# A selective-scan tower on one core: x and delta projections issued ahead of ScalarE through five PSUM banks, gate projections last

## Chip, cores and metric

The kernel runs on one core of a Trainium2 chip. The metric is the device time of one execution in microseconds (us): the median of several, lower is better.

## What is computed

2048 tokens are embedded (width 192) and go through three selective-scan (Mamba) layers, and then through one mixture-of-experts block with attention. The change lies in the three scan layers. Two of them (layers 0 and 1 below) have 16 states and a rank-12 step projection, the third (layer 2) has 64 states and a rank-1 step. Cut to what matters, a layer is:

```
def _mamba_block(x, in_proj_w, conv_w, conv_b, x_proj_w, dt_proj_w, dt_proj_b, A_log, D, out_proj_w):
    xz = x @ in_proj_w
    xr, res = jnp.split(xz, 2, axis=-1)
    xc = conv_general_dilated(xr, conv_w, ...)          # 4 taps, each channel for itself
    xr = jax.nn.silu(xc + conv_b)
    A = -jnp.exp(A_log)
    x_dbl = xr @ x_proj_w
    dt, Bm, Cm = jnp.split(x_dbl, [DT_RANK, DT_RANK + D_STATE], axis=-1)
    delta = jax.nn.softplus(dt @ dt_proj_w + dt_proj_b)
    y = _selective_scan(xr, delta, A, Bm, Cm, D)        # h = exp(delta*A) h + delta*B*u;  y = C h + D u
    return y * jax.nn.silu(res) @ out_proj_w
```

The layer computes on 384 inner channels (3 groups of 128 partitions, index `j` or `m`) and 2048 time steps (4 chunks of 512, index `c`), all in float32.

## The kernel before

One instruction stream is written out by hand for each engine, and semaphores tie the streams together; the order in the code is the order of issue. Each layer has a norm, then a **prelude** that makes everything the scan needs, then the scan loop over pairs of states, then the output projection. The scan loop of a layer starts only when its prelude is done. The prelude of a layer, engine by engine:

- **TensorE (PE)** makes the inner inputs (`project`, L1094, 12 groups through banks 0 to 2), then goes through the chunks (loop at L1118). For each chunk it does the **x projection** (L1127; in layer 2 also L1133 for the one step row, into bank 3), which needs the activated inputs `u` of the chunk; its results lie in bank 4 or 5. Then come the three **delta projections** of the chunk (L1143, in layer 2 L1145) with the step rows that ScalarE has copied out. They use banks 6 and 7 in turn, so each waits until ScalarE has read the one before the last (`s_dt_x`). The **gate projections** (`project_gate`, L1094) of chunk 0 stand behind chunk 1, those of chunks 1 to 3 behind the loop. Then come the transposes of B (L1157) and of delta times u (L1167), and then the scan (from L1198).
- **ScalarE (ACT)** copies the inner inputs out (`take_xr`, L571), applies Silu after the convolution (`silu_u`, L577), and goes through the chunks: it copies the projected rows (L604, layer 2 L607), in chunks 0 and 1 also does `silu_u` of chunks 2 and 3, and takes Relu and Abs of each delta projection (L614, L615: six instructions a chunk). Softplus is max(x,0) + ln(1 + exp(-|x|)): `log_exp` does Exp (L583) and Ln (L586) for two chunks at once, each behind a table load. Behind chunk 1 stand `log_exp((0, 1))` and the gate of chunk 0 (`take_gate`, L592, again behind a table load); behind chunk 3 come the Exp of A (L620), `log_exp((2, 3))` and the gates of chunks 1 to 3. Then B is copied (L628, L630), the first half of the transposed products (L634), and the first products with B (L641), with which the scan starts. L634 waits for delta of all chunks (`s_delta`).
- **VectorE (DVE)** does the convolution (`convolve`, L813 and L817), in layer 2 copies the B and C rows (`take_bc`, L823), and finishes delta (`log1p`, L831 to L833, and L850 for chunks 2 and 3).
- **GpSimd (POOL)** adds the Exp to the Relu in chunks 0 and 1 (L463) and multiplies delta by u (L466).
- **SyncE (SP)** stores the C rows and delta and loads them back in the forms in which the scan wants them, and loads the next layer's weights when `s_gate_in` says that all gates are projected.

The banks in use are given by two lines, the table and the place where the delta bank is chosen:

```
GATE_BANKS = (0, 0, 3, 0)
act.activation(delta[:, j, ck(c)], bn(6 + item % 2), ACT.Relu, bias=vec_sb[:, 2, k, j:j + 1])
```

## Time and profile before

| | us |
|---|---|
| median of 3 runs | 2874.75 |
| lowest and highest | 2872.55, 2877.49 |
| the profiled execution: its own time | 2875.9 |
| the profiled execution: its span, first to last instruction | 2873.9 |

### The profile page before, as it was taken

How to read it: one execution, taken by the hardware profiler on the slowest of the kernel's cores; microseconds unless marked ns; L12 is line 12 of the kernel's file. 1: busy time of each engine (PE TensorE's matmuls, PEld its weight loads, DVE VectorE, ACT ScalarE, POOL GpSimd, SP SyncE). 2: the span in 40 equal slices, each digit the busy share in tenths (PEclk: the TensorE clock that was granted, in tenths of full speed). 3: DMA queues.
4: the chain of work that ended last, by engine and by line, in shares of the span. 5: the costliest groups of instructions: out<-in, count | busy, mean ns of one | idle time of the engine just before them, and what ended most of it. 6: DMA issues, size and time to landing. Idle time of an engine off the chain costs nothing.

```text
span 2873.9 us, 42845 instructions
## 1 busy us (share of the span) xinstructions
PE 2469.2 (86%) x11706; PEld 1072.1 (37%) x11706; DVE 2247.9 (78%) x2618; ACT 2046.1 (71%) x3303; POOL 1527.1 (53%) x841
## 2 busy tenths in 40 slices
PE   5888988889898888888888888885599989999998
PEld 2244432444433444444444444433232222222233
DVE  3689967799855899999999999956278878888421
ACT  1799955899726999999999999912326556566720
POOL 2289951599802899999999999930400000000000
PEclk9799998899998999999999999985769999999999
DMA  3212100322102111211211111120230010000000
GB/s 54 57 51 69 44 19 0 95 59 58 28 0 62 44 37 37 56 36 37 59 37 37 37 33 37 37 45 0 87 111 6 12 28 6 12 7 0 1 0 22
DMA packets 64881, 104.53 MB, mean 36 GB/s; under 512 B 15852, under 2 KB 23023, under 8 KB 64688
## 3 DMA queue, kind: packets, MB, share of 16 engines
q1 hardware_dynamic: 62320, 95.47, 12.6%
q0 software_dynamic: 2464, 7.87, 1.4%
q8 instruction: 48, 0.79, 0.1%
q14 instruction: 49, 0.40, 0.0%
HBM read 77.20 MB, written 16.52 MB: 33 GB/s over the span
## 4 chain that ended last, share of the span: by engine, by line
PE 48%; ACT 22%; DVE 13%; issue 11%; DMA 2%; SPq 1%; ACTq 1%; DVEq 1%; POOL 0%; POOLq 0%
ACT region L641 11%; PE bank L1198 8%; ACT weights L665 7%; DVE region L892 7%; PE bank L1311 6%; PE bank L1182 6%; PE bank L1340 5%; PE bank L1324 5%; PE bank L1215 2%; PE bank L1094 2%; PE bank L1430 2%; PE bank L1381 1%; PE bank L1127 1%; DVE region L817 1%; DMA spare<-c_row 1%
## 5 line engine op out<-in xcount | busy, mean ns | idle before, releaser
L495 POOL TENSOR_TENSOR region<-region,c_row 128x1024 f32<-128x1024 f32 x576 | 1250.5, 2212 | 52.4 <-DVE region L892 51.2
L892 DVE TENSOR_TENSOR_SCAN region<-weights,state,bank 128x512 f32<-128x512 f32 x864 | 1028.6, 1259 | 23.8 <-PE bank L1198 21.5
L641 ACT ACTIVATE region<-scratch,spare 128x384 f32<-128x384 f32 x1344 | 793.8, 606 | 11.4 <-PE bank L1198 10.9
L1198 PE MATMUL bank<-ident,region 128*128 128x128 f32 x4608 | 641.5, 283 | 156.8 <-ACT region L641 142.2
L1198 PEld LDWEIGHTS bank<-ident,region 128*128 128x128 f32 x4608 | 501.9, 143 | 641.9 <-DVE region L892 469.6
L1182 PE MATMUL bank<-region,fold 128*64 128x512 f32 x2304 | 633.6, 630 | 29.3 <-DVE region L858 26.5
L973 DVE TENSOR_REDUCE max_part<-bank 128x1 f32<-128x512 f32 x768 | 478.2, 683 | 128.8 <-PE bank L1311 128.6
L725 ACT ACTIVATE scratch<-bank 128x1024 f32<-128x1024 f32 x384 | 373.1, 1021 | 229.6 <-PE bank L1340 229.4
L665 ACT ACTIVATE weights<-scratch,a 128x512 f32<-128x512 f32 x576 | 412.5, 716 | 11.6 <-DVE region L892 11.4
L665 ACT ACTIVATE weights<-spare,a 128x512 f32<-128x512 f32 x576 | 409.6, 711 | 3.4 <-DVE region L892 3.3
L892 DVE TENSOR_TENSOR_SCAN region<-weights,bank 128x512 f32<-128x512 f32 x288 | 328.1, 1202 | 29.1 <-PE bank L1198 22.1
L1311 PE MATMUL bank<-region,spare 96*128 96x512 bf16 x512 | 193.6, 427 | 38.5 <-DMA spare<-qk_parts 34.2
L326 POOL DMA_DIRECT2D spare<-qk_parts x8 | 5.5, 682 | 415.9 <-ACT scratch L725 415.9
L1324 PE MATMUL bank<-scratch,region 128*32 128x512 f32 x1536 | 204.1, 608 | 0.4 <-ACT scratch L725 0.4
L1182 PEld LDWEIGHTS bank<-region,fold 128*64 128x64 f32 x2304 | 115.9, 136 | 141.9 <-issue 90.5
L1340 PE MATMUL bank<-spare,region 99*128 (+1 forms) x512 | 156.0, 391 | 14.3 <-DMA spare<-c_row 12.1
L475 POOL TENSOR_TENSOR region<-scratch,spare 128x384 f32<-128x384 f32 x192 | 163.8, 854 | 5.3 <-ACT scratch L634 5.3
L463 POOL TENSOR_TENSOR region<-region,scratch 128x1536 f32<-128x1536 f32 x6 | 20.5, 3444 | 262.4 <-ACT scratch L583 262.4
L1094 PE MATMUL bank<-region,weights 96*128 96x512 f32 x288 | 140.1, 647 | 0.2 <-ACT region L592 0.2
L1311 PEld LDWEIGHTS bank<-region,spare 96*128 (+1 forms) x512 | 43.6, 102 | 189.5 <-DVE max_part L973 115.1
L1311 PE MATMUL bank<-scratch,spare 96*128 96x512 bf16 x256 | 89.0, 393 | 6.2 <-DMA spare<-qk_parts 3.4
L1094 PEld LDWEIGHTS bank<-region,weights 96*128 96x128 f32 x288 | 59.3, 209 | 84.6 <-issue 82.1
(198 smaller groups left out, 1818.3 us busy)
## 6 DMA issues: line engine op xcount, KB each, us to landing
c_row<-c_rows SPq DMA_DIRECT2D x384, 128.0 KB, 2.9
spare<-region SPq DMA_DIRECT2D x12, 384.0 KB, 6.3
scratch<-region SPq DMA_DIRECT2D x12, 384.0 KB, 6.8
delta_rows<-region SPq DMA_DIRECT2D x6, 768.0 KB, 4.1
spare<-delta_rows SPq DMA_DIRECT2D x6, 768.0 KB, 8.7
scratch<-delta_rows SPq DMA_DIRECT2D x6, 768.0 KB, 8.5
qk_parts<-scratch SPq DMA_DIRECT2D x12, 384.0 KB
qk_parts<-region SPq DMA_DIRECT2D x12, 384.0 KB
```

What stands on the lines that cost most here:

```text
L495: pool.tensor_tensor(group[:, :, 0:CK], group[:, :, 1:CK + 1], c_row[:, i, :].unsqueeze(1).broadcast_to([P, 2, CK]), ALU.mult).then_inc(s_ ...
L641: act.activation(bu_t[:, i, b, :, m, :], dtu_t[:, 4 * c + b], ACT.Copy, scale=b_t[:, bass.ds(s * 2 + ((4 * c + b) * n + 2 * i + m), 1)]).t ...
L665: act.activation(a_slot[:, (UNITS * i + u_) % A_SLOTS, :], d_rep[c % 2][:, u_, :], ACT.Exp, scale=a_sb[k][:, u_, bass.ds(s + i, 1)]).then_ ...
L725: act.activation(p_slot[:, 2 * (kt % 2) + half], bank[:, 2 * half:2 * half + 2, :], ACT.Exp).then_inc(f_p, 1)
L892: dve.tensor_tensor_scan(h_slot[:, NJ * i + j, half, 1:CK + 1], a_slot[:, (UNITS * i + u_) % A_SLOTS, :], bn(BU_BANK + (UNITS * i + u_) % ...
L973: dve.tensor_reduce(max_part[:, m // 4, m % 4:m % 4 + 1], bank[:, 5 + m % MAX_RING, :], AX_X, ALU.max).then_inc(f_mred, 1)
L1094: ins = pe.matmul(bn(b), w_in_sb[:, i, m * P:(m + 1) * P], xn[:, i, ck(c)], start=i == 0, stop=i == 1)
L1182: ins = pe.matmul(bank[D64 * half:D64 * half + D64, j, :], fold[:], h_slot[:, NJ * i + j, half, 0:CK], start=first, stop=last, tile_positi ...
L1198: ins = pe.transpose(bank[:, BU_BANK + (UNITS * i + u_) % BU_BANKS, b * P:(b + 1) * P], bu_t[:, i, b, u_].rearrange("p n d -> p (n d)"), i ...
L1311: pe.matmul(bank[:, 5 + m % MAX_RING, :], q_stack[0:KR, q_cols(c, head, P, qt * P)], k_stack[g % 2][0:KR, head, r * CK:(r + 1) * CK], star ...
L1324: ins = pe.matmul(bank[32 * h:32 * h + 32, 4, :], v_sb[:, kt, HG * g + h, :], p_slot[:, 2 * (kt % 2) + h // 2, h % 2, :], start=kt == 0, s ...
L1340: ins = pe.matmul(bank[:, h, :], k_stack[g % 2][0:KR + 3, h, kt * P:(kt + 1) * P], q_stack[0:KR + 3, q_cols(c, h, CK)], start=True, stop=True)
```

## The change

PE's loop over chunks is cut into `project_x(c)` and `project_dt(c)`, and put in the order x0 x1 dt0 x2 dt1 x3 dt2 dt3. All four gate projections come behind it. The delta projections go through five banks (6, 7, 0, 1, 2) instead of two, so a delta projection waits for the fifth before it. The gate of chunk 0 moves to banks 3 to 5; chunk 1's gate (banks 0 to 2) now waits until ScalarE has read every delta projection, and the gates of chunks 2 and 3 until it has taken the gate two before.

On ScalarE the rows of chunk c+1 are copied before the Relu and Abs of chunk c; `log_exp((0, 1))` stands before the Relu and Abs of chunk 2; all gates are taken last. VectorE in layer 2 copies B and C rows of chunks 0 and 1 between convolutions.

```
--- before.py
+++ after.py
@@ -43,7 +43,8 @@
 LAG = 3
 ACT_PARTS = 7
 OUT_BANKS = ((3, 4), (5, 6), (0, 1), (2, 7))
-GATE_BANKS = (0, 0, 3, 0)
+GATE_BANKS = (3, 0, 3, 0)
+DT_BANKS = (6, 7, 0, 1, 2)
 
 
 E = 4
@@ -591,35 +592,45 @@
                     for m in range(NJ):
                         act.activation(gate[:, m, ck(c)], bn(GATE_BANKS[c] + m), ACT.Silu).then_inc(s_gate, 1)
 
+                def take_rows(c):
+
+                    if k < 2:
+                        act.wait_ge(s_bc_rows, NC * k + c + 1)
+                        act.activation(rows[0:2 * n + TOK_R, ck(c)], bank[0:2 * n + TOK_R, 4 + c % 2, :], ACT.Copy).then_inc(s_dt_sb, 1)
+                    else:
+                        act.wait_ge(s_dt_in, c + 1)
+                        act.activation(dt_low[k][0:1, ck(c)], bn(3, 1), ACT.Copy).then_inc(s_dt_sb, 1)
+
+                def relu_abs(c):
+
+                    for j in range(NJ):
+                        item = NJ * c + j
+                        b = DT_BANKS[item % len(DT_BANKS)]
+                        act.wait_ge(s_dt_proj, NJ * NC * k + item + 1)
+                        act.activation(delta[:, j, ck(c)], bn(b), ACT.Relu, bias=vec_sb[:, 2, k, j:j + 1])
+                        act.activation(soft[:, c, j], bn(b), ACT.Abs, bias=vec_sb[:, 2, k, j:j + 1]).then_inc(s_dt_x, 1)
+
                 take_xr(0)
                 take_xr(1)
                 take_xr(2)
                 silu_u(0)
                 take_xr(3)
                 silu_u(1)
-                for c in range(NC):
-
-                    if k < 2:
-                        act.wait_ge(s_bc_rows, NC * k + c + 1)
-                        act.activation(rows[0:2 * n + TOK_R, ck(c)], bank[0:2 * n + TOK_R, 4 + c % 2, :], ACT.Copy).then_inc(s_dt_sb, 1)
-                    else:
-                        act.wait_ge(s_dt_in, c + 1)
-                        act.activation(dt_low[k][0:1, ck(c)], bn(3, 1), ACT.Copy).then_inc(s_dt_sb, 1)
-                    if c < 2:
-                        silu_u(c + 2)
-
-                    for j in range(NJ):
-                        item = NJ * c + j
-                        act.wait_ge(s_dt_proj, NJ * NC * k + item + 1)
-                        act.activation(delta[:, j, ck(c)], bn(6 + item % 2), ACT.Relu, bias=vec_sb[:, 2, k, j:j + 1])
-                        act.activation(soft[:, c, j], bn(6 + item % 2), ACT.Abs, bias=vec_sb[:, 2, k, j:j + 1]).then_inc(s_dt_x, 1)
-                    if c == 1:
-                        log_exp((0, 1))
-                        take_gate(0)
+                take_rows(0)
+                take_rows(1)
+                silu_u(2)
+                relu_abs(0)
+                take_rows(2)
+                silu_u(3)
+                relu_abs(1)
+                take_rows(3)
+                log_exp((0, 1))
+                relu_abs(2)
+                relu_abs(3)
                 act.wait_ge(s_a_log, k + 1)
                 act.activation(a_sb[k][:], a_sb[k][:], ACT.Exp).then_inc(s_a_mat, 1)
                 log_exp((2, 3))
-                for c in range(1, NC):
+                for c in range(NC):
                     take_gate(c)
                 act.wait_ge(s_gate, NJ * NC * (k + 1))
 
@@ -834,11 +845,13 @@
 
                 for c in range(NC):
                     convolve(c)
+                    if k == 2 and c >= 2:
+                        take_bc(c - 2)
                 dve.wait_ge(s_spread, NC * (k + 1))
                 for j in range(NJ):
                     dve.tensor_scalar(diag[:, j, :], ident[:], vec_sb[:, 1, k, j:j + 1], None, ALU.mult).then_inc(s_diag, 1)
                 if k == 2:
-                    for c in range(NC):
+                    for c in range(2, NC):
                         take_bc(c)
                 log1p(0)
                 log1p(1)
@@ -1096,13 +1109,10 @@
 
                 def project_gate(c):
 
-                    if c == 2:
-                        pe.wait_ge(s_dt_sb, NC * (k + 1))
-                        if k == 2:
-                            pe.wait_ge(s_bc_sb, NC)
-                    elif c:
-
-                        pe.wait_ge(s_gate, NJ * (NC * k + (c + 1) // 2))
+                    if c == 1:
+                        pe.wait_ge(s_dt_x, NJ * NC * (k + 1))
+                    elif c >= 2:
+                        pe.wait_ge(s_gate, NJ * (NC * k + c - 1))
                     for m in range(NJ):
                         ins = project(c, NJ + m, GATE_BANKS[c] + m)
                     ins.then_inc(s_gate_in, 1)
@@ -1115,7 +1125,7 @@
                             pe.wait_ge(s_xr, item - 2)
                         project(c, m, item % 3).then_inc(s_xr_in, 1)
                 pe.wait_ge(s_xr, NJ * NC * (k + 1))
-                for c in range(NC):
+                def project_x(c):
 
                     pe.wait_ge(s_u, NJ * (NC * k + c + 1))
                     if c >= 2:
@@ -1133,19 +1143,31 @@
                             ins = pe.matmul(bn(3, 1), w_x_sb[k][:, j, G:G + 1], u[:, j, ck(c)], start=j == 0, stop=j == NJ - 1)
                         ins.then_inc(s_dt_in, 1)
 
+                def project_dt(c):
+
                     pe.wait_ge(s_dt_sb, NC * k + c + 1)
                     for j in range(NJ):
                         item = NJ * c + j
-                        if NJ * NC * k + item >= 2:
-                            pe.wait_ge(s_dt_x, NJ * NC * k + item - 1)
+                        if NJ * NC * k + item >= len(DT_BANKS):
+                            pe.wait_ge(s_dt_x, NJ * NC * k + max(0, item + 1 - len(DT_BANKS)))
+                        b = DT_BANKS[item % len(DT_BANKS)]
                         if k < 2:
                             w, low = w_dt_sb[2 * n:2 * n + R, k, j * P:(j + 1) * P], dt_low[k][2 * n:2 * n + R, ck(c)]
-                            pe.matmul(bn(6 + item % 2), w, low, start=True, stop=True, tile_position=(2 * n, 0)).then_inc(s_dt_proj, 1)
+                            pe.matmul(bn(b), w, low, start=True, stop=True, tile_position=(2 * n, 0)).then_inc(s_dt_proj, 1)
                         else:
-                            pe.matmul(bn(6 + item % 2), ones[0:1, :], dt_low[k][0:1, ck(c)], start=True, stop=True).then_inc(s_dt_proj, 1)
-                    if c == 1:
-                        project_gate(0)
-                for c in range(1, NC):
+                            pe.matmul(bn(b), ones[0:1, :], dt_low[k][0:1, ck(c)], start=True, stop=True).then_inc(s_dt_proj, 1)
+
+                project_x(0)
+                project_x(1)
+                project_dt(0)
+                project_x(2)
+                project_dt(1)
+                project_x(3)
+                project_dt(2)
+                project_dt(3)
+                if k == 2:
+                    pe.wait_ge(s_bc_sb, NC)
+                for c in range(NC):
                     project_gate(c)
                 pe.wait_ge(s_gate, NJ * NC * (k + 1))
                 pe.wait_ge(s_dt_x, NJ * NC * (k + 1))

```

PE in the prelude of layer 0, behind the projections of the inner inputs. L1127 is an x projection, L1143 a delta projection, L1094 a gate projection. Before:

```order
L1143 MATMUL bank<-weights,w_dt_sb 128x512 [waits s_dt_sb]
L1143 MATMUL bank<-weights,w_dt_sb 128x512
L1143 MATMUL bank<-weights,w_dt_sb 128x512 [waits s_dt_x]
L1127 MATMUL bank<-region,w_x 44x512 [waits s_u]
L1127 MATMUL bank<-region,w_x 44x512 x2
L1143 MATMUL bank<-weights,w_dt_sb 128x512 [waits s_dt_x,s_dt_sb]
L1143 MATMUL bank<-weights,w_dt_sb 128x512 [waits s_dt_x] x2
L1094 MATMUL bank<-region,weights 128x512 x6
L1127 MATMUL bank<-region,w_x 44x512 [waits s_dt_sb,s_u]
L1127 MATMUL bank<-region,w_x 44x512 x2
L1143 MATMUL bank<-weights,w_dt_sb 128x512 [waits s_dt_x,s_dt_sb]
L1143 MATMUL bank<-weights,w_dt_sb 128x512 [waits s_dt_x] x2
```

and in the changed kernel (L1137 is the x projection, L1156 the delta projection, L1107 the gate projection):

```order
L1137 MATMUL bank<-region,w_x 44x512 [waits s_u,s_xr]
L1137 MATMUL bank<-region,w_x 44x512 x2
L1137 MATMUL bank<-region,w_x 44x512 [waits s_u]
L1137 MATMUL bank<-region,w_x 44x512 x2
L1156 MATMUL bank<-weights,w_dt_sb 128x512 [waits s_dt_sb]
L1156 MATMUL bank<-weights,w_dt_sb 128x512 x2
L1137 MATMUL bank<-region,w_x 44x512 [waits s_dt_sb,s_u]
L1137 MATMUL bank<-region,w_x 44x512 x2
L1156 MATMUL bank<-weights,w_dt_sb 128x512 [waits s_dt_sb]
L1156 MATMUL bank<-weights,w_dt_sb 128x512
L1156 MATMUL bank<-weights,w_dt_sb 128x512 [waits s_dt_x]
```

The x projection of chunk 1 stands ahead of the delta projections of chunk 0, each wait for `s_dt_x` inside the first two batches of delta projections is gone but one, and the six gate matmuls between the chunks are gone.

ACT in the same prelude, from the Abs of chunk 1's last delta projection. Before (L583 Exp, L586 Ln, L592 gate, L604 row copy, L614 Relu):

```order
L615 ACTIVATE scratch<-bank,vec_sb 128x512
L583 ACT_TABLE_LOAD
L583 ACTIVATE scratch<-scratch 128x1536 [waits s_dt_x]
L583 ACTIVATE scratch<-scratch 128x1536
L586 ACT_TABLE_LOAD
L586 ACTIVATE region<-scratch 128x3x512 [waits s_exp]
L586 ACTIVATE region<-scratch 128x3x512
L592 ACT_TABLE_LOAD
L592 ACTIVATE region<-bank 128x512 [waits s_gate_in]
L592 ACTIVATE region<-bank 128x512 x2
L604 ACTIVATE weights<-bank 44x512 [waits s_bc_rows]
L614 ACTIVATE region<-bank,vec_sb 128x512 [waits s_dt_proj]
```

and in the changed kernel (L584 Exp, L587 Ln, L599 row copy, L610 Relu):

```order
L611 ACTIVATE scratch<-bank,vec_sb 128x512
L599 ACTIVATE weights<-bank 44x512 [waits s_bc_rows]
L584 ACT_TABLE_LOAD
L584 ACTIVATE scratch<-scratch 128x1536 [waits s_dt_x]
L584 ACTIVATE scratch<-scratch 128x1536
L587 ACT_TABLE_LOAD
L587 ACTIVATE region<-scratch 128x3x512 [waits s_exp]
L587 ACTIVATE region<-scratch 128x3x512
L610 ACTIVATE region<-bank,vec_sb 128x512 [waits s_dt_proj]
```

The gate of chunk 0 with its table load has left this place, and the row copy stands before Exp and Ln.

## Rows read from the trace of the kernel before

**Rows 1.** Windows, the three preludes.
```profile
76.90:145.70 68.80, 57.80 (x96) 18.51 (x96) 43.30 (x40) 48.11 (x65) 18.42 (x5) 0.78 0.26 59
460.70:528.50 67.80, 56.79 (x96) 18.34 (x96) 43.16 (x40) 48.02 (x64) 18.42 (x5) 0.80 0.26 60
855.10:934.50 79.40, 70.90 (x145) 24.81 (x145) 47.28 (x44) 49.17 (x67) 20.07 (x5) 0.82 0.24 57
```

**Rows 2.** Timeline of ACT, prelude of layer 0.
```profile
79.85 0.59 ACT L604 ACTIVATE weights<-bank 44x512 f32<-44x512 f32 x1 [1.03 <-PE bank L1127]
...
83.87 0.67 ACT L614 ACTIVATE region<-bank,vec_sb 128x512 f32<-128x512 f32 x1
84.44 0.68 ACT L615 ACTIVATE scratch<-bank,vec_sb 128x512 f32<-128x512 f32 x1
...
99.45 1.28 ACT L583 ACT_TABLE_LOAD   x1
...
107.79 1.28 ACT L592 ACT_TABLE_LOAD   x1
...
120.72 0.59 ACT L604 ACTIVATE weights<-bank 44x512 f32<-44x512 f32 x1 [3.70 <-PE bank L1127]
...
127.23 1.28 ACT L620 ACT_TABLE_LOAD   x1
...
135.71 1.28 ACT L592 ACT_TABLE_LOAD   x1
...
144.08 1.57 ACT L592 ACTIVATE region<-bank 128x512 f32<-128x512 f32 x3 [3.78 <-PE bank L1094]
...
147.47 4.39 ACT L634 ACTIVATE scratch<-bank 128x384 f32<-128x384 f32 x8
152.01 3.65 ACT L641 ACTIVATE region<-scratch,spare 128x384 f32<-128x384 f32 x7 [0.16 <-ACT scratch L634]
```

**Rows 3.** Timeline of PE, prelude of layer 0.
```profile
77.04 2.77 PE L1127 MATMUL bank<-region,w_x 128*44 128x512 f32 x6 [0.69 <-ACT region L571]
...
87.17 5.35 PE L1127 MATMUL bank<-region,w_x 128*44 128x512 f32 x6
...
98.06 7.94 PE L1094 MATMUL bank<-region,weights 96*128 96x512 f32 x12
...
125.84 18.21 PE L1094 MATMUL bank<-region,weights 96*128 96x512 f32 x36
```

**Rows 4.** Timeline of DVE, prelude of layer 0.
```profile
84.32 6.04 DVE L817 SCALAR_TENSOR_TENSOR region<-region,conv_w_sb 128x512 f32<-128x512 f32 x9
...
106.50 3.48 DVE L831 TENSOR_SCALAR scratch<-scratch 128x1536 f32<-128x1536 f32 x1 [15.55 <-ACT region L586]
...
130.17 3.43 DVE L850 TENSOR_TENSOR region<-region,scratch 128x1536 f32<-128x1536 f32 x2 [1.19 <-ACT scratch L583]
...
144.76 1.76 DVE L833 TENSOR_TENSOR region<-region 128x1536 f32<-128x1536 f32 x1
```

**Rows 5.** Windows, two neighbouring stretches of layer 1 (PEclk is the granted clock).
```profile
502.60:506.00 3.40, 2.72 (x7) 0.70 (x5) 1.88 (x2) 1.22 (x3) 1.40 (x1) 0.99 0.31 39
506.00:507.00 1.00, 0.63 (x2) 0.31 (x2) 0.00 (x0) 1.00 (x3) 1.00 (x1) 0.50 0.77 180
```

**Rows 6.** Timeline of PE and ACT, prelude of layer 1.
```profile
460.75 2.77 PE L1127 MATMUL bank<-region,w_x 128*44 128x512 f32 x6 [0.69 <-ACT region L571]
...
530.53 1.71 ACT L634 ACTIVATE scratch<-bank 128x384 f32<-128x384 f32 x3 [0.32 <-PE bank L1167]
```

**Rows 7.** Timeline of PE, POOL, DVE and ACT, prelude of layer 2.
```profile
855.18 2.84 PE L1127 MATMUL bank<-region,w_x 128*128 128x512 f32 x6 [0.69 <-ACT region L571]
...
915.62 5.07 POOL L466 TENSOR_TENSOR region<-region 128x1536 f32<-128x1536 f32 x1 [3.49 <-DVE region L833]
915.63 6.68 DVE L850 TENSOR_TENSOR region<-region,scratch 128x1536 f32<-128x1536 f32 x2
...
934.49 1.26 ACT L634 ACTIVATE scratch<-bank 128x384 f32<-128x384 f32 x3 [1.61 <-DVE region L833]
```

## The prediction

> **What bounds the kernel now.** The change lies in the preludes of the three scan layers, so I read the table by windows for those stretches first. They are 68.8, 67.8 and 79.4 us long, 216 us of the span of 2873.9, and in none of them is an engine busy throughout: ScalarE works 48.1, 48.0 and 49.2 us in them, TensorE 57.8, 56.8 and 70.9 at a clock of 0.78 to 0.82 [rows 1]. So a prelude is a chain that changes engines. The timelines by engine show its links. The reader should see a ping-pong in layer 0: x projection on PE, row copy on ACT, delta projections on PE, Relu and Abs on ACT, and each waits for the other. ACT idles 1.03 us before the first row copy and 3.70 us before the last [rows 2]. Much of PE's part runs at half clock: the x projection takes 2.77 us at 77.04 and 5.35 us at 87.17 [rows 3]. What the scan waits for at the end is ACT's L634, which needs two chains to be finished: the gates (the last starts at 144.08, ends at 145.65, then B is transposed and copied), and delta (DVE's L833 ends at 146.52) [rows 2, 4]. L634 starts at 147.47. In layer 2 it starts at 934.49 and is released by DVE: there the delta chain comes last [rows 7]. A gain must therefore come in both chains.
>
> **Layer 0 replayed with five banks, at full clock.** I keep the durations and put the new order on them. The x projections of chunks 0 and 1 run from 77.04 to 82.2 (twice 2.6, the 2.77 less the overlap of the tail) and their results reach ACT 2.8 us after their start, as 79.85 after 77.04 [rows 2, 3]: ACT copies rows 0 at 79.85 and rows 1 at 82.4, Silu of chunk 2 takes it to 84.8. The delta projections of chunk 0 are ready meanwhile (PE 82.2 to 84.8), and the six Relu and Abs pass in steps of 0.57 (83.87 to 84.44) without a wait: 88.2. Rows 2 to 88.7. The next bound is no engine of the change: the convolution of chunk 3 ends on DVE at 90.36 [rows 4], and with the lag that Silu of chunk 2 had (it ended 0.8 us after its convolution) Silu of chunk 3 ends at 91.1. Relu and Abs of chunk 1 end at 94.5. PE does x projection 2 from 84.9, delta 1 to 90.1, x projection 3 from 91.15 to 93.7, so rows 3 are there, and are copied by 95.1, where the last row copy was at 120.72 [rows 2]. Exp and Ln of two chunks take what they took, 107.79 - 99.45 = 8.3 [rows 2]: 103.4. Then twelve Relu and Abs, 12 x 0.57 = 6.9: 110.3. Before, the same point was 127.23 [rows 2], so ACT has gained 17 us. From there to the last Silu table are 135.71 - 127.23 = 8.5 [rows 2]: it starts at 118.8, the first gate at 120.0.
>
> *Gate chain.* PE waits for the last delta projection's bank until 104.6 and falls to half clock. The gate of chunk 0 then takes the 7.94 us of the group at 98.06 [rows 3], that of chunk 1 5.2 (12 x 0.43 us at full clock), done at about 119, ahead of ACT. But the gate of chunk 2 needs the banks of chunk 0's, which ACT frees at 121.5, and chunks 2 and 3 take 2 x 5.2 on PE: the last gate starts on ACT at 132.1 and ends at 133.7. Before, it was 145.65: 12.0 gained, 5 less than the 17, because four gates stand behind the last Silu table where three stood. B's transposes and copy add 1.8: 135.5.
>
> *Delta chain.* Ln of chunk 0 is done 4.4 us earlier than before (102.0 for 106.4), so L831 starts at 102.1 for 106.50 [rows 4] and the two chunks end at 116.8. VectorE then meets no wait any more before L850. That removes an idle stretch but makes a collision: POOL's L466 of chunk 1 starts at the same time. In layer 0 L850 took 3.43 with POOL idle [rows 4], in layer 2, beside L466, 6.68 [rows 7]. I take 6.7 and keep 3.4 as the other end. With the 12.1 of the last two chunks delta is done at 117.0 + 18.8 = 135.8. So both chains end within 0.4 us of each other, and L634 starts at 135.9 for 147.47: **11.6 us**.
>
> **Layers 1 and 2.** Layer 1 has the same prelude 383.7 us later (460.75 for 77.04), and L634 was at 530.53, which is 146.8 on layer 0's scale [rows 6]: 146.8 - 135.9 = **10.9 us**. In layer 2 each x projection has a second batch of six (the step row), 2.7 us, so ACT's Exp starts later on this scale: x projections run 855.18 to 865.5, 868.2 to 873.3 and 876.0 to 881.2; rows 3 at 882.0, Ln of chunk 0 at 888.9, delta done at 889.0 + 14.8 + 18.8 = 922.7, last gate at 920.8 and B's larger copy at 923.2. L634 starts at 923.3 for 934.49 [rows 7]: **11.2 us**. The VectorE copies moved between convolutions (0.7 us each) delay chunk 3's Silu by that much, in a place where ACT waits for PE; nothing. Sum at full clock: 11.6 + 10.9 + 11.2 = 33.7.
>
> **The clock.** Here the trace says less. The x projections now follow batches of delta projections without a pause. In layer 1 the stretch from 502.6 to 506.0 had PE busy 2.72 of 3.4 us, mostly with such delta projections (12 rows of the array), and behind it the clock went to 0.50 [rows 5]. So dense work of this kind does not hold the level of 2.4 GHz for sure. Ends: nothing, or an x projection at 5.35 for 2.77 twice and a batch of delta projections twice as long, of which some 5 us a layer reach ACT at the last row copy. I take 2 us in layers 0 and 1 and 1.5 in layer 2, whose x projections are twice as long and keep PE occupied: 5.5. 33.7 - 5.5 = **28.2 us**.
>
> The Trainium skill speaks for another value: TensorE: Matmul & The Clock Gate, section Why this matters for your kernels, holds that throughput drops are avoided by leaving no long idle gap between bursts of matmuls. By that rule the stretch from 77 to 98 stays at full clock and the sum is 33.7; the row above, a fall after a stretch 80% busy, speaks against relying on it.
>
> **What else moves.** SP stores the C rows some 25 us earlier and loads the next layer's weights some 12 us earlier, both hidden: it waits for delta next. The loads of delta for chunks 0 and 1 begin 4 us earlier and have ended long before L641. The store of chunk 3's delta follows the delta chain as in layer 2, where L641 followed L634 after the same five microseconds. One table load of 1.28 us less per layer (Silu for the gate of chunk 0) is in the replay. The scans have the same instructions; their clock may fall differently, for which I allow 2 us either way.
>
> **Rivals.**
> 1. *The clock holds* through the x and delta projections: 33.7 us gained, 2841. For it: PE waits far less between them than before. Against: the fall behind a busy stretch [rows 5]. 0.20. This is the case that the page of the Trainium skill named above describes.
> 2. *Half clock throughout:* 5 us in each prelude, and the gates of chunks 2 and 3, which follow PE's pause of 2 to 3 us, 2.5 us more each time: 33.7 - 15 - 7.5 = 11.2 gained, 2863; partly so, 2858. For it: PE pauses from 98 to 104.6 and at 119. Against: both of layer 0's pauses are shorter than the work around them. 0.18.
> 3. *Nothing gained:* the change's order brings ACT to the gates only 5 us earlier, for instance since Silu of chunk 3 is later than I think. Within 6 us of before. 0.04.
> 4. *Slower:* the place is the end of the prelude. Behind the last Silu table 9.9 us passed before (135.71 to 145.65); now it is 14.9, for the gates of chunks 2 and 3 start only when ACT has emptied banks. That costs 5 us a layer, 15 in all, 2890. It decides when ACT arrives there less than 5 us earlier than before; I find 17. 0.04.
> 5. *The change works better still*, L850 without the collision, scans at a better clock: 36 or more. 0.04.
>
> **How the numbers follow.** The forecast has 0.50: 28 us against the median of 2874.75 is 2847 (the profiled execution, of 2875.9, is 1.1 above the median, its span 0.9 below; the gain is a difference inside it, so I subtract it from the median). The range takes in rival 1 with the allowance for the scans (36 gained, 2838) and most of rival 2 (13 gained, 2862). A measurement of this kernel can tell 0.2%, 5.7 us, from no change. Faster by more: the forecast and rivals 1, 2 and 5, 0.92. Rival 3: 0.04. Rival 4: 0.04.
>
> **What would show it.** In the changed kernel's timeline of layer 0: Exp's table load on ACT at about 97 (99.45 before, but now with rows 3 copied), the Exp of A at 112, the last gate at 134 to 136, L634's successor at about 138, each behind the x projection of chunk 0 starting at 77. L850 takes 6.7 rather than 3.4. The first gate of the last four is ready before ACT asks for it; the third makes ACT wait 3.7 us or more. PE's x projections 2 and 3 at 2.8 us each mean rival 1, at 5.3 both rival 2. The prediction is wrong if ACT still waits between row copies, or if L634 is released by something that is neither the gates nor delta.

## The result, and the profile after

| | us | ratio to before, 95% interval |
|---|---|---|
| before, 5 runs taken beside it | 2875.9 (2872.6 to 2877.5) | |
| changed kernel, 5 runs | 2861.0 (2856.1 to 2865.0) | 0.9950 (0.9935 to 0.9964) |
| forecast | 2847 (2838 to 2862) | |

Faster, by 14.9 us where 28 were forecast: inside the stated range, near its slow end. The profiled execution is the lowest of the five, 2856.1 with a span of 2854.1.

**ScalarE did what was forecast up to the gates.** Its timeline in layer 0 of the changed kernel (start, busy, instructions, in brackets the idle time and its releaser; L599 row copy, L584 Exp, L593 gate, L645 first copy of the products):

```profile
93.48 0.60 ACT L599 ACTIVATE weights<-bank 44x512 f32<-44x512 f32 x1
94.09 1.28 ACT L584 ACT_TABLE_LOAD   x1
...
117.85 1.28 ACT L593 ACT_TABLE_LOAD   x1
119.14 3.04 ACT L593 ACTIVATE region<-bank 128x512 f32<-128x512 f32 x6
129.47 1.57 ACT L593 ACTIVATE region<-bank 128x512 f32<-128x512 f32 x3 [7.28 <-PE bank L1107]
134.62 1.57 ACT L593 ACTIVATE region<-bank 128x512 f32<-128x512 f32 x3 [3.58 <-PE bank L1107]
137.53 0.39 ACT L639 ACTIVATE spare<-bank 128x256 f32<-128x256 f32 x1 [1.33 <-PE bank L1179]
138.19 4.31 ACT L645 ACTIVATE scratch<-bank 128x384 f32<-128x384 f32 x8 [0.28 <-PE bank L1189]
```

The last row copy waits for nothing, where it waited 3.70 us [rows 2]. The first x projection starts at 75.22 here, so the Exp table comes 18.9 us behind it (18.1 forecast) and the Silu table 42.6 us (41.8 forecast). Then ACT waits 7.28 us for the third gate (chunk 2) and 3.58 for the fourth. L645 starts 63.0 us behind the first x projection; 70.4 before [rows 2, 3], 58.9 forecast. The gates are late because of what PE does (L1137 x projection, L1156 delta projection, L1107 gate):

```profile
75.22 5.35 PE L1137 MATMUL bank<-region,w_x 128*44 128x512 f32 x12 [0.69 <-ACT region L572]
80.50 3.09 PE L1156 MATMUL bank<-weights,w_dt_sb 12*128 12x512 f32 x6
83.52 4.17 PE L1137 MATMUL bank<-region,w_x 128*44 128x512 f32 x6
...
103.62 2.07 PE L1156 MATMUL bank<-weights,w_dt_sb 12*128 12x512 f32 x2 [5.08 <-ACT scratch L611]
105.62 12.86 PE L1107 MATMUL bank<-region,weights 96*128 96x512 f32 x24
120.77 13.81 PE L1107 MATMUL bank<-region,weights 96*128 96x512 f32 x24 [2.29 <-ACT region L593]
```

The gates of chunks 2 and 3 are the last row: 24 records in 13.81 us, behind a pause of 2.29. The x projection at 83.52 takes 4.17 for 2.77, with no pause ahead of it. The windows of those stretches (length, busy PE, PEld, DVE, ACT, POOL, granted clock, DMA share, GB/s) show the clock of both, 0.65 and 0.76:

```profile
80.50:83.50 3.00, 3.00 (x7) 1.03 (x6) 3.00 (x7) 2.89 (x5) 0.00 (x0) 0.91 0.00 0
83.50:87.60 4.10, 4.10 (x7) 0.94 (x6) 4.10 (x7) 2.98 (x6) 0.00 (x0) 0.65 0.00 0
...
120.80:134.60 13.80, 13.78 (x24) 5.68 (x24) 13.59 (x7) 2.96 (x6) 4.08 (x2) 0.76 0.42 118
```

Layers 1 and 2, timeline of PE:

```profile
452.89 5.35 PE L1137 MATMUL bank<-region,w_x 128*44 128x512 f32 x12 [0.69 <-ACT region L572]
...
460.93 4.47 PE L1137 MATMUL bank<-region,w_x 128*44 128x512 f32 x6
...
499.89 13.69 PE L1107 MATMUL bank<-region,weights 96*128 96x512 f32 x24 [2.40 <-ACT region L593]
...
843.20 2.84 PE L1137 MATMUL bank<-region,w_x 128*128 128x512 f32 x6 [0.69 <-ACT region L572]
...
901.34 12.26 PE L1107 MATMUL bank<-region,weights 96*128 96x512 f32 x24 [1.81 <-ACT region L593]
```

The delta chain came as forecast, the collision too. Timeline of DVE in layer 0:

```profile
115.77 6.65 DVE L863 TENSOR_TENSOR region<-region,scratch 128x1536 f32<-128x1536 f32 x2
...
132.81 1.76 DVE L844 TENSOR_TENSOR region<-region 128x1536 f32<-128x1536 f32 x1
```

L863 (L850 in the kernel before, where it took 3.43 in this place [rows 4]) takes 6.65 beside POOL's L467, and delta ends 59.4 us behind the first x projection, 58.8 forecast.

**A ledger for the experiments.** A prelude is counted from the start of its first x projection to ACT's first product with B (L641 before, L652 after). Before it is 75.0 + 74.2 + 84.0 = 233.2 us in the three layers, after 67.4 + 68.8 + 78.5 = 214.7: 18.5 us gained. The two profiled executions differ by 19.8 in their spans, but the medians by 14.9: by the medians 3.6 us are lost elsewhere.

### The profile page after: what moved, and what is told of

Its sections match the earlier page's. It is cut to its first block, busy times and chain, and to the rows that moved or that the text cites. A ratio compares the mean times of both kernels' runs of the same rounds, so it can differ in the third digit from the quotient of the medians.

```text
span 2854.1 us, 42840 instructions
## 1 busy us (share of the span) xinstructions
PE 2456.7 (86%) x11706; PEld 1072.4 (38%) x11706; DVE 2256.8 (79%) x2618; ACT 2039.2 (71%) x3300; POOL 1531.5 (54%) x841
## 4 chain that ended last, share of the span: by engine, by line
PE 50%; ACT 22%; issue 11%; DVE 10%; DMA 3%; ACTq 1%; SPq 1%; DVEq 1%; POOL 1%; POOLq 0%
ACT region L652 11%; PE bank L1220 9%; ACT weights L676 7%; DVE region L905 7%; PE bank L1333 7%; PE bank L1204 6%; PE bank L1362 5%; PE bank L1346 5%; PE bank L1107 4%; PE bank L1237 2%; PE bank L1452 2%; PE bank L1403 1%; PE bank L1137 1%; DMA spare<-c_row 1%; PE bank L1074 1%
## 5 line engine op out<-in xcount | busy, mean ns | idle before, releaser
L652 ACT ACTIVATE region<-scratch,spare 128x384 f32<-128x384 f32 x1344 | 791.1, 604 | 13.9 <-PE bank L1220 13.4
L1107 PE MATMUL bank<-region,weights 96*128 96x512 f32 x288 | 141.1, 653 | 6.5 <-ACT region L593 6.5
L1107 PEld LDWEIGHTS bank<-region,weights 96*128 96x128 f32 x288 | 60.0, 211 | 89.2 <-issue 80.2
```

Of the source, the lines that this page charges most:

```text
L652: act.activation(bu_t[:, i, b, :, m, :], dtu_t[:, 4 * c + b], ACT.Copy, scale=b_t[:, bass.ds(s * 2 + ((4 * c + b) * n + 2 * i + m), 1)]).t ...
L1107: ins = pe.matmul(bn(b), w_in_sb[:, i, m * P:(m + 1) * P], xn[:, i, ck(c)], start=i == 0, stop=i == 1)
```

## Experiments

The main theory: the half clock stretches the x projections of chunks 2 and 3 and the last two gates; ScalarE's order and the five banks give what was forecast. Each ratio is against the kernel before, timed beside that run (its medians are 2875.3 to 2876.3). A prelude sum comes from the one profiled execution of each kernel.

**The changed kernel again, and before again.** Nothing edited.

> The changed kernel itself, timed again. If the 20 us that its profiled execution gained over the profiled execution before is typical, the median lies 18 to 20 us under the kernel before; if that execution was a lucky one, the median again gains about 15 us with a spread of some 9 us, and the new trace shows where an ordinary execution is slower: by one theory in the x and delta projections (clock), by the other in the scans, whose clock falls differently.

> The changed kernel once more, unchanged, as one look beside before. Theory (what the preludes gain is the same in every execution, and the rest of the span varies with where the clock falls in scans and attention): preludes 214 to 215.5 us in sum, scans of layers 0 and 1 each either 275.4 or 278.3, attention anywhere from 643 to 651. Rival (the kernel's order itself costs some 3 us outside the preludes): scans 275.4 and 278.4 and attention 650 again.

> The kernel before, for a second trace of it: its three preludes (first x projection to first product with B) should again sum to 233 us, and the rest of its span shows how much the scans vary by themselves. If the rest is again 2641, the 2639 to 2648 of the changed orders mean that a shorter prelude makes what follows slower; if it is anywhere in that range, it is spread.

The changed kernel gave 2858.7 us the second time (2851.2 to 2865.6, 6 runs), ratio 0.9936 (0.9921 to 0.9952), and 2863.7 the third time, one run; before gave 2874.8. The preludes are 214.6 and 214.2 us (before 233.4): the gain of 18.5 is the same in each execution, within 0.5. Outside them the three executions of the changed kernel spent 2639.4, 2644.5 and 2647.7 us, the two of before 2640.7 and 2639.3. The attention stretch has the same 3107 TensorE records or one more in all of them. As windows, the changed kernel's first and third execution:

```profile
2070.70:2714.30 643.60, 600.72 (x3107) 178.28 (x3105) 500.23 (x839) 375.47 (x393) 6.89 (x10) 0.93 0.06 19
```
```profile
2068.70:2722.10 653.40, 609.36 (x3108) 180.49 (x3105) 501.19 (x839) 375.96 (x392) 6.87 (x10) 0.91 0.06 19
```

Same work, 9.8 us apart, and PE busy 8.6 us longer at a lower clock. Before had 646.5 and 646.3. The scans of layers 0 and 1, each from its first product with B to the last addition of its output projection, varied between 275.3 and 278.4 us. Both theories of the third run missed: one scan was 276.4, and attention 653.4. So the changed kernel is spread more widely (2851 to 2866 in 12 runs) than before (2870 to 2882 in 36), and in its three traces the difference lies where the clock falls in code that the change doesn't touch. Whether it falls there more often, and why, stays open: before has only two traces.

**No pause ahead of the last gates.** Two matmuls on data that is there, into bank 6, which is free by then, fill most of PE's wait for the gates' banks:

```
                     elif c >= 2:
+                        if c == 2:
+                            keep_warm(2, 6)
                         pe.wait_ge(s_gate, NJ * (NC * k + c - 1))
```

> Two idle matmuls into bank 6 fill PE's pause ahead of the gates of chunks 2 and 3. Theory 1 (what is missing of the forecast gain is the half clock of those gates): the 24 instructions take 10.5 us instead of 13.8, each prelude ends 2 to 3 us earlier, 6 to 9 us in all against the changed kernel. Theory 2 (delta is bound as late as the gates, the gates' clock costs nothing): within 2 us of the changed kernel. Theory 3 (the pause is so short that two matmuls overrun it): no gain or 1 to 2 us slower.

2855.2 us (2851.0 to 2855.8), ratio 0.9923 (0.9911 to 0.9936); preludes 206.8, 7.9 less than with the change alone, the 6 to 9 of theory 1. Timeline of PE, layer 0, and the window of its last row:

```profile
105.74 12.90 PE L1107 MATMUL bank<-region,weights 96*128 96x512 f32 x24
118.48 1.88 PE L1064 MATMUL bank<-resid,ones 96*128 96x512 f32 x4
120.88 10.57 PE L1107 MATMUL bank<-region,weights 96*128 96x512 f32 x24 [0.52 <-ACT region L593]
...
120.90:131.40 10.50, 10.50 (x24) 4.45 (x24) 10.36 (x6) 2.97 (x6) 4.11 (x2) 1.00 0.56 156
```

The same 24 gate records take 10.57 us for 13.81, at a granted clock of 1.00 for 0.76, when 0.52 us of pause stands ahead of them for 2.29; so they do in layers 1 and 2, behind 0.69 and 0.17. The length of the pause doesn't decide alone: in layer 0 of the changed kernel's third execution they took 10.57 behind 2.75 us. In the other eight of the nine places of its three executions they took 12.26 to 13.82, behind 1.80 to 2.44. PE in the exception:

```profile
123.20 10.57 PE L1107 MATMUL bank<-region,weights 96*128 96x512 f32 x24 [2.75 <-ACT region L593]
```

**Eight banks for the gates.** Each gate matmul group has a bank of its own until the ninth, so PE need not wait for ACT:

```
-GATE_BANKS = (3, 0, 3, 0)
+GATE_OF = (3, 4, 5, 0, 1, 2, 6, 7, 3, 4, 5, 0)
...
+                        if g >= 8:
+                            pe.wait_ge(s_gate, NJ * NC * k + g - 7)
+                        project(c, NJ + m, GATE_OF[g]).then_inc(s_gate_in, 1)
```

> The gates go through all eight banks, so PE projects eight of twelve while ScalarE is still at Exp and Ln, and only four wait for it. Theory 1: the gate chain ends 4 to 6 us earlier, delta becomes the last chain, and each prelude ends 3 to 3.6 us earlier (the distance from delta's end to ScalarE's copy of the transposed products in the changed kernel's trace: 138.2 - 134.6 in layer 0), 8 to 10 us in all. Theory 2 (delta already binds): within 2 us.

2852.7 us (2848.7 to 2855.1), ratio 0.9917 (0.9904 to 0.9929); preludes 207.6. All 48 gate records now stand in one row:

```profile
108.03 23.05 PE L1108 MATMUL bank<-region,weights 96*128 96x512 f32 x48
```

B's copy starts 58.4, 60.0 and 68.0 us behind the first x projection, where it was 62.3, 63.6 and 73.8: in every layer delta is last now. Two different remedies give 7.9 and 7.1 us of prelude, so the loss at the last gates is real. The cleaner figure is the 7.9: with the two matmuls the Exp tables come when they do in the changed kernel, while here those of layers 0 and 1 come 1.5 us later and that of layer 2 1.7 us earlier, by where the clock falls at the x projections. The medians are 3.5 and 6.0 us below the 2858.7 of the changed kernel timed beside them, less than the preludes gain and less than the changed kernel's own spread.

**Two delta banks.** All else as in the changed kernel:

```
-DT_BANKS = (6, 7, 0, 1, 2)
+DT_BANKS = (6, 7)
```

> The changed kernel's order with the two banks of before for the delta projections. If the five banks carry the gain, this loses 10 us or more of it. If the order carries it: each third delta projection is ready 0 to 1 us after ScalarE asks, 1 to 4 us a layer, 3 to 12 us slower than the changed kernel and still faster than before.

2890.1 us (2885.1 to 2890.5), ratio 1.0044 (1.0031 to 1.0057): slower than before; preludes 238.1, for 214.7 with five banks and 233.2 before. The Exp table comes 27.3 us behind the first x projection, for 18.9. PE, layer 0:

```profile
95.41 2.07 PE L1156 MATMUL bank<-weights,w_dt_sb 12*128 12x512 f32 x2 [1.75 <-ACT scratch L611]
97.41 4.86 PE L1137 MATMUL bank<-region,w_x 128*44 128x512 f32 x6
102.20 1.98 PE L1156 MATMUL bank<-weights,w_dt_sb 12*128 12x512 f32 x4
112.43 7.21 PE L1156 MATMUL bank<-weights,w_dt_sb 12*128 12x512 f32 x8 [8.26 <-ACT scratch L611]
119.57 23.82 PE L1107 MATMUL bank<-region,weights 96*128 96x512 f32 x48
```

The x projection of the next chunk stands behind a delta projection that waits for a bank, and PE stands still through Exp and Ln.

**Two delta banks and gate 0 back between.** As the last, with `project_gate(0)` behind `project_dt(1)` and `take_gate(0)` behind `log_exp((0, 1))`:

```
-DT_BANKS = (6, 7, 0, 1, 2)
+DT_BANKS = (6, 7)
...
                 project_dt(1)
+                project_gate(0)
                 project_x(3)
```

> The changed kernel's order of x and delta projections and its order on ScalarE, but with the two delta banks of before, and gate 0 back between (behind the delta projections of chunk 1 on TensorE, behind Exp and Ln of chunks 0 and 1 on ScalarE). Against the two-bank kernel with all gates last (2890.1) it tells what the place of gate 0 costs; against before (2876) what the order of x and delta projections does without the banks. Theory (four gates behind the last Silu table cost 5 us a layer, the fourth rival's price, where ScalarE does not come there early; the order alone gives nothing): about 2875, within 6 us of before, and 12 to 18 faster than 2890. Rival A (the order costs by itself, since x projections wait behind delta projections that wait for two banks): 2884 to 2892, gates' place free. Rival B (the order gives half the gain even with two banks): 2860 to 2868.

2891.2 us (2886.6 to 2895.3), ratio 1.0057 (1.0043 to 1.0070). Rival A's time holds: with two banks the new order costs some 15 us against before. That the place of gate 0 is free holds for the medians alone. The preludes are 244.6, 6.5 us more than with all gates last and 11.4 more than before, since gate 0 on PE now holds up the last row copy; the rest of the profiled span is 8.2 us shorter than in the two-bank kernel above (2640.2 for 2648.4), which is within what the rest varies by. ACT, layer 0:

```profile
108.57 0.59 ACT L599 ACTIVATE weights<-bank 44x512 f32<-44x512 f32 x1 [10.28 <-PE bank L1136]
109.18 1.28 ACT L584 ACT_TABLE_LOAD   x1
```

**Delta projections with 44 rows.** The step rows lie in partitions 32 to 43. The matmul now takes all 44 partitions, with zeros in the weights of the first 32, so the sums are the same, and so is the number of columns:

```
-w, low = w_dt_sb[2 * n:2 * n + R, k, j * P:(j + 1) * P], dt_low[k][2 * n:2 * n + R, ck(c)]
-pe.matmul(bn(b), w, low, start=True, stop=True, tile_position=(2 * n, 0)).then_inc(s_dt_proj, 1)
+w, low = w_dt_sb[0:2 * n + R, k, j * P:(j + 1) * P], dt_low[k][0:2 * n + R, ck(c)]
+pe.matmul(bn(b), w, low, start=True, stop=True).then_inc(s_dt_proj, 1)
```

> The delta projections of layers 0 and 1 contract over 44 rows (the rows of B and C with zero weights) instead of 12; the product is the same. If few rows are why the clock falls behind these batches, the x projections of chunks 2 and 3 take 2.8 us instead of 4.2 to 4.5, and Exp's table load comes 18.9 us after the first x projection in both layers (18.9 to 20.3 in the two traces of the changed kernel); 0 to 3 us less in all. If the pauses of PE are why, the traces look as those of the changed kernel. Layer 2 is not touched.

2857.8 us (2846.3 to 2860.9, 6 runs), ratio 0.9934 (0.9919 to 0.9949). The profiled execution is the fastest of them; preludes 205.0. PE, layer 0, and the window of the x projection of chunk 2:

```profile
80.28 2.84 PE L1157 MATMUL bank<-weights,w_dt_sb 44*128 44x512 f32 x6
83.05 2.77 PE L1138 MATMUL bank<-region,w_x 128*44 128x512 f32 x6
85.75 2.84 PE L1157 MATMUL bank<-weights,w_dt_sb 44*128 44x512 f32 x6
89.14 2.77 PE L1138 MATMUL bank<-region,w_x 128*44 128x512 f32 x6 [0.55 <-ACT region L578]
...
119.68 10.57 PE L1108 MATMUL bank<-region,weights 96*128 96x512 f32 x24 [1.25 <-ACT region L593]
...
83.00:85.70 2.70, 2.70 (x7) 0.64 (x6) 2.70 (x6) 2.70 (x6) 0.00 (x0) 1.00 0.00 0
```

The x projections of chunks 2 and 3 take 2.77 us each in layers 0 and 1, for 4.17 to 4.47 in three of four places, and the Exp table comes at 18.0 us in both, the figure of the full-clock replay. A wider matmul costs nothing (2.84 as with 12 rows) and the clock stays, 1.00 for 0.65. In layer 2, which the edit doesn't touch, the two x projections still take 4.54 and 4.30. The preludes are 9.7 us shorter, where 0 to 3 were expected: 3.2 of it is the Exp table, and 6.4 the last gates of layers 0 and 1, whose pauses shrank to 1.25 and 1.35 us and which take 10.57 too. The edit changes two things, the rows and the place of the matmul in the array (`tile_position`); which of them counts wasn't tried. The median alone doesn't show the gain; the other five executions left no trace, so where they spend it isn't known.

**Gate 0 between the delta projections of chunk 3.** As with eight gate banks, and PE does gate 0 before the last delta projection instead of waiting for its bank (the gates behind it wait for single banks):

```
-                project_dt(3)
+                project_dt(3, (0, 1))
...
+                project_gate(0)
+                project_dt(3, (2,))
```

> As gate8, and the gate of chunk 0 is projected in PE's pause ahead of the last delta projection, with waits by single banks. The gates end still earlier. If delta is the last chain in gate8, as its trace says (delta 60.8 us after the first x projection, B copied at 58.4), nothing is gained: within 2 us of gate8. If the gates or PE's clock behind them still count (the transposes, the start of the scan), 2 to 5 us faster.

2853.3 us (2845.0 to 2855.3), ratio 0.9911 (0.9896 to 0.9927); preludes 207.6, the same as with eight gate banks alone: the gates are early enough, delta is last.

**The same, with POOL's product short.** This kernel leaves out most of delta times u (8 of 512 steps are multiplied), so that POOL is out of VectorE's way:

```
-pool.tensor_tensor(dtu[:, :, ck(c)], delta[:, :, ck(c)], u[:, :, ck(c)], ALU.mult)
+pool.tensor_tensor(dtu[:, :, c * CK:c * CK + 8], delta[:, :, c * CK:c * CK + 8], u[:, :, c * CK:c * CK + 8], ALU.mult)
```

> As fill, but POOL multiplies only 8 of each 512 columns of delta and u, so the output is wrong and VectorE has the memory port for itself in most of the delta chain. If VectorE's long instructions there (6.65 for L863, 4.9 for L843) are the collision with POOL, they take 3.4 and 1.8, delta ends 9 to 10 us earlier in each layer and the gates are last again, at 55 to 58 us after the first x projection: 2 to 4 us a layer under fill, 6 to 12 in all. If they are long for another reason, no change.

2845.0 us (2839.1 to 2854.2, 4 runs), ratio 0.9885 (0.9869 to 0.9901); preludes 201.9 in the profiled execution, the slowest of the four. DVE, layer 0:

```profile
111.91 1.76 DVE L844 TENSOR_TENSOR region<-region,scratch 128x1536 f32<-128x1536 f32 x1
...
116.44 3.43 DVE L864 TENSOR_TENSOR region<-region,scratch 128x1536 f32<-128x1536 f32 x2 [0.88 <-ACT scratch L584]
```

L864 is back at 3.43, and L844, which took 4.87 beside POOL, at 1.76. Delta ends 53.1, 51.7 and 61.3 us behind the first x projection for 60.7, 60.8 and 71.9, and the gates are last again. So the collisions cost the delta chain 8 to 9 us in layers 0 and 1, of which the gates hide all but 0.1 and 1.5 us. In layer 2 it is 10.6, and 4.2 of prelude, but 1.7 us of both is an Exp table that comes earlier there. Of the three collisions a layer, the two of L844 stand in before too (L832 took 4.86); only that of L864, 3.2 us, came with the change in layers 0 and 1.

**Both repairs.** 44 rows, eight gate banks, and gate 0 between (the edits of the last three, with POOL's product whole).

> Both edits together: the changed kernel with eight gate banks and gate 0 between the delta projections of chunk 3 (2853.3 alone) and with 44-row delta projections (2857.8 alone, 2844.3 the span of its profiled execution). Theory (the preludes lose to the half clock at two separate places, the x projections of chunks 2 and 3, and the last gates, so the two repairs add): x projections of chunks 2 and 3 at 2.8 us, Exp table 18.0 us after the first x projection of layers 0 and 1, gate chain no longer last, L634 at 58 to 60 us after x0 in layers 0 and 1 and at 72 in layer 2; preludes 203 or less in sum, time 2843 to 2850. Rival (one repair is enough, delta and POOL are the next bound): preludes 204 to 207, time 2850 to 2856, no faster than the better of the two by more than 3 us.

2842.2 us (2841.8 to 2844.5, 4 runs), ratio 0.9888 (0.9872 to 0.9903): faster than both kernels, 33.1 us less than before. The theory's preludes hold (203 or less), its time of 2843 to 2850 was 0.8 us too high. Preludes 201.3; L646, the copy that was L645, starts 58.5, 58.5 and 70.3 us behind the first x projection, where 58 to 60 and 72 were expected. ACT, layer 0:

```profile
122.44 1.57 ACT L594 ACTIVATE region<-bank 128x512 f32<-128x512 f32 x3 [1.42 <-PE bank L1109]
128.38 1.57 ACT L594 ACTIVATE region<-bank 128x512 f32<-128x512 f32 x3 [4.36 <-PE bank L1109]
131.53 0.38 ACT L640 ACTIVATE spare<-bank 128x256 f32<-128x256 f32 x1 [1.58 <-PE bank L1183]
133.45 1.25 ACT L646 ACTIVATE scratch<-bank 128x384 f32<-128x384 f32 x3 [1.54 <-DVE region L846]
```

Outside the preludes its median leaves 2842.2 - 201.3 = 2640.9, for 2875.3 - 233.3 = 2642.0 before: here nothing is given back. The last 16 gate records still run at the lower clock in part: they take 9.72, 10.20 and 8.83 us behind pauses of 5.43, 4.46 and 3.43, where 24 take 10.57 at full clock. In this kernel they are no longer what the copy waits for.

## Why the prediction was half right

**ScalarE's replay: right in layers 0 and 1, but for the clock.** Exp table 0.8 us later than replayed in layer 0, Silu table 0.9; with 44 rows, at full clock, the Exp table is where the replay has it in both layers. The two-bank kernel shows that the five banks carry this.

**Delta chain: right**, with 6.65 us for L863 where 6.7 was taken; the short product confirms the cause. It ended 0.6 us late in layer 0, and 2.0 and 4.4 us late in layers 1 and 2, where it followed the late Exp table. The Trainium skill, SBUF — State Buffer, section Who interferes with whom, says that a VectorE instruction with two inputs in SBUF contends with a GpSimd one that reads SBUF; the trace agrees, 6.65 beside 3.43.

**The step that failed: "chunks 2 and 3 take 2 x 5.2 on PE", and with it the clock term of 5.5 us.** For the last two gates the forecast took the full clock; it had the fall only at gate 0 (7.94 us) and, as an allowance, at the x projections. From the start of the last 24 gate records to the last gate on ACT, 10.6 us were taken; it was 13.85, 13.73 and 12.30, which is 8.1 us over the three layers. The Exp table came 0.8 and 2.3 us late in layers 0 and 1, which the clock explains (at 44 rows both are gone), and in layer 2 rows 3 came 3.9 us later than replayed, of which 3.4 are x projections longer than 2.84 and 2.73: 7.0 us. The x projections of chunks 2 and 3 that lost the clock took 4.17 to 4.54, between the 2.8 of rival 1 and the 5.3 of rival 2. That is 15.1 of the 16.2 by which L634 came later than the full-clock replay (4.1 + 5.5 + 6.6), for 5.5 allowed. The mechanism stood in rival 2, which priced it at 7.5 us for the gates and gave 2858 when only partly so, and was held to be unlikely because "both of layer 0's pauses are shorter than the work around them". That was no argument: behind pauses of 1.80 to 2.44 us the clock was lost in eight places of eight, and with most of the pause filled in none of three. Both repairs together bring layers 0 and 1 to 58.5, where the full-clock replay has 58.9, and the time to 2842, where rival 1 has 2841. That the times agree so well is in part luck: that kernel takes its gates off the chain by more banks and another order, and its layer 2 is at 70.3 for 68.1. The measured 2861.0 lies in the stated range because the range took in most of rival 2.

**The rest.** 16.2 - 5.5 = 10.7 us of the miss of 13.3 are this; the stretch from L634 to L641 became 1.0 us shorter in sum; and 3.6 us were given back outside the preludes, beyond the 2 us allowed for the scans. Of that only the spread is shown, not why this order meets it.

**The two ends.** That "both chains end within 0.4 us of each other" was wrong, for the same reason: in the changed kernel the gates were last in every layer, B's copy ending 3.3, 3.2 and 2.9 us behind delta. Rival 4's price for four gates behind the last Silu table was real and too low: from that table to the end of the last gate 18.3 us passed in layer 0, for 9.9 before and the 14.9 of rival 4, against an arrival of ACT 16 us earlier. What the place of gate 0 costs was tried with two banks only; all gates last was not tried alone with five.

**The skill's rule.** On the chip PE worked without a pause from 75.22, at a granted clock of 1.00 to 80.5, 0.91 to 83.5 and 0.65 behind it. The Trainium skill, TensorE: Matmul & The Clock Gate, section Why this matters for your kernels, ties throughput drops to long idle gaps between bursts. The trace does not agree: the x projections had no pause ahead of them, and the pauses of 1.80 to 2.44 us ahead of the last gates, behind which the clock was lost, are shorter than the gaps that the section speaks of. In both places the trace decides.

## What to carry to other kernels

A chain that crosses engines is won by letting each producer run ahead, and here that took banks: the same order with two banks is 14 us slower than before. When a replay shows two chains ending together, price the half clock on every TensorE batch of both, behind each pause and behind each dense run of matmuls with few rows, and not only where the old trace showed it. A TensorE wait on the critical chain that other useful work, or more banks, can fill is worth filling even when it is only 2 us long: what it can cost is the clock of the batch behind it.

## What the runs showed of the chip

- The same delta projection on 12 rows (at a tile position of its own) or on 44 takes the same time, 2.84 us for six records in most places, but not the same clock. Behind six records of 12 rows the x projections of chunks 2 and 3 in layers 0 and 1 took 4.08 to 5.35 us in 25 of 28 places, in the seven traces with five delta banks and such records; behind six of 44 rows they took 2.77 in all eight, in two traces.
- The same 24 records took 10.57 us behind pauses of 0.52 and 1.25 us and 13.81, 13.69 and 12.26 behind 2.29, 2.40 and 1.81, but once 10.57 behind 2.75. The clock was 1.00 (2.4 GHz) in the first case and 0.76 in the 13.81, a mean between its two levels, 1.2 and 2.4 GHz. So the length of the pause alone doesn't decide.
- Executions of one program differ by up to 9.8 us in one stretch of 650, with 3107 and 3108 TensorE records and the clock at 0.93 and 0.91 of full speed.
